# Attention and expert layer: the front unrolled, in chunks of four tiles, with one staged row per token

## The diff under test

The front's loops over batches are unrolled on every engine. A batch's work behind the attention goes in two chunks of four tiles, with a chain of squares, powers, logits, choice and places for each. The logits come from rows that are not scaled yet, and the scale follows on the logits. A token's staged row now carries (gate, token) pairs of all 16 experts, so that one row, of 288 words instead of 258, serves its four scatters, and the staging holds eight tiles instead of two. Statistics of all batches' inputs are taken at the start. The fills are dealt out anew over the batches: 6, 12, 12 and 18, most of them behind the second chunk. The gate table that was built after the tables is no longer needed.

```diff
-    ROW = D + 2
-    FILLS = 3 * (E // B)
+    ROW = D + 2 * E
+    CH = TB // 2
+    EARLY_FILLS, LATE_FILLS = (2, 2, 2, 0), (4, 10, 10, 18)
...
-        stage = sb("stage", [P, 2, TOP, ROW])
+        stage = sb("stage", [P, TB, ROW])
...
+            def send_rows(i):                           # GpSimd
+                scatter(i, 0)
+                u_power(2 * i + 1)
+                for j in range(1, 5):
+                    scatter(i, j)
+                if i + 1 < B:
+                    att_power(2 * i + 2)
+                scatter(i, 5)
+                if i + 1 < B:
+                    u_power(2 * i + 2)
+                    att_power(2 * i + 3)
+                for j in range(6, TB):
+                    scatter(i, j)
...
             def front(i):                               # TensorE
+                attend(i)
+                for p in range(2):
+                    turn_t(2 * i, p)
+                for p in range(2):
+                    route(2 * i, p)
+                if next_batch:
+                    gram_of(i + 1, range(CH))
+                ranks_of(2 * i)
...
+                for n in early_fills(i):
+                    turn_weights(n)
+                ranks_of(2 * i + 1)
                 if next_batch:
                     mixer_of(i + 1)
+                else:
+                    count_all()
+                for n in late_fills(i):
+                    turn_weights(n)
...
+            def notes_of(i, c):                         # VectorE
+                for j in HALF[c]:
+                    wait(dve, rows_sent[j], 16 * TOP * i)
+                q = 2 * i + c
+                to = stage[:, c * CH:(c + 1) * CH, D:ROW].rearrange("p j (e n) -> p j e n", n=2)
+                dve.tensor_copy(to[:, :, :, NOTE_GATE], gate_all[:, tiles_of(q), :])
+                dve.tensor_copy(to[:, :, :, NOTE_TOKEN].bitcast(I32),
+                                token[:, tiles_of(q)].unsqueeze(2).to_broadcast([P, CH, E]))
...
-                dve.tensor_copy(to[:, 1:TOP, 0:D].bitcast(F16),
-                                own.unsqueeze(1).to_broadcast([P, TOP - 1, 2 * D])).then_inc(staged, 1)
...
             def front(i):                               # VectorE
+                attention_added(i, 0)
+                t_of_x(i, 0)
+                choose(2 * i)
+                gates_of(2 * i)
+                places_of(2 * i)
+                notes_of(i, 0)
+                low_rows(i, 0)
+                attention_added(i, 1)
+                t_of_x(i, 1)
+                choose(2 * i + 1)
                 if next_batch:
+                    largest_scores(i + 1)
+                gates_of(2 * i + 1)
+                places_of(2 * i + 1)
+                if next_batch:
+                    scale_probs(i + 1)
...
+                for n in early_fills(i):
+                    low_weights(n)
+                if i + 2 < B:
+                    for n in range(2):
+                        norm_of(i + 2, n)
+                if next_batch:
+                    if i > 0:
+                        notes_of(i, 1)
+                        low_rows(i, 1)
+                    for n in late_fills(i):
+                        low_weights(n)
...
             paddings()
-            stage_rows(B - 1, last_side, 2)
             tiles_up_to = tile_sums()
-            stage_rows(B - 1, last_side, 3)
             experts_ahead(tiles_up_to)
...
             step_addresses()
-            for b in range(B):
-                mark_experts(b)
...
+            notes_of(B - 1, 1)
+            low_rows(B - 1, 1)
+            for n in late_fills(B - 1):
+                low_weights(n)
+            step_onehots()
```

More of the change, by code:

```diff
@@ L100, in moe_block, with early_fills, late_fills @@
     ROW_MAX = E * REGION
-    POWERS = 3 * B + 1
+    X_SCALE = math.sqrt((1.0 + EPS) / D) / U_SCALE
     HALF = [range(TB // 2), range(TB // 2, TB)]
-    FILLS = 3 * (E // B)
-    assert FILLS == 12 and TB == 8 and B % 2 == 0
+    EARLY_FILLS, LATE_FILLS = (2, 2, 2, 0), (4, 10, 10, 18)
+    FILLS = 3 * E
+    assert sum(EARLY_FILLS) + sum(LATE_FILLS) == FILLS and TB == 8 and B == 4
+    def early_fills(i):
+        first = sum(EARLY_FILLS[:i]) + sum(LATE_FILLS[:i])
+        return range(first, first + EARLY_FILLS[i])
+    def late_fills(i):
+        first = sum(EARLY_FILLS[:i + 1]) + sum(LATE_FILLS[:i])
+        return range(first, first + LATE_FILLS[i])
     x_dram = x.rearrange("b (p j) d -> (b p) (j d)", p=P)
@@ L492, in _, with power, x_power, att_power @@
                       allow_small_or_imprecise_dtypes=True).then_inc(consts, 1)
[L494 to L511, removed]
+            def power(to, of):
+                return pool.tensor_tensor(to, of, pow_half[:, 0:of.shape[1]], ALU.pow)
+            def x_power(n, tiles):
+                pool.wait_ge(x_var_ready, n)
+                power(x_rstd[:, tiles], x_var[:, tiles]).then_inc(x_rstd_ready, 1)
+            def att_power(q):
+                pool.wait_ge(att_var_ready, q + 1)
+                at = slice(q * CH, (q + 1) * CH)
+                power(att_rstd[:, at], att_var[:, at]).then_inc(att_rstd_ready, 1)
+            def u_power(q):
+                pool.wait_ge(u_var_ready, q + 1)
+                at = slice(q * CH, (q + 1) * CH)
+                power(u_rstd[:, at], u_var[:, at]).then_inc(u_rstd_ready, 1)
+            def scatter(i, j):
+                pool.wait_ge(staged, TB * i + j + 1)
                 apart(pool)
@@ L514, in scatter @@
                     pool.indirect_dma_start(
[L515 to L545, removed]
+                        rows, bass.IndirectOffsetOnAxis(ap=row_i[:, i % 2, j * TOP + k:j * TOP + k + 1], axis=0),
@@ new lines, in _ @@
+            x_power(1, slice(0, CH))
+            x_power(2, slice(CH, TB))
+            x_power(3, slice(TB, B * TB))
+            att_power(0)
+            u_power(0)
+            att_power(1)
+            for i in range(B):
+                send_rows(i)
+            pool.wait_ge(ffn_var_ready, 1)
+            power(ffn_rstd[:], ffn_rstd[:]).then_inc(ffn_power, 1)
+            pool.wait_ge(ffn_power, 1)
+            pool.tensor_tensor(ffn_bias[:], x_mean_neg[:], ffn_rstd[:], ALU.mult).then_inc(ffn_scales_ready, 1)
@@ L630, in mixer_out @@
                 copy(mixer.rearrange("p c d -> p (c d)"), bank[4][:, :]).then_inc(mixer_copied, 1)
[L632 to L642, removed]
@@ new lines, in x_square_of, with att_var_of @@
+            def x_square_of(i, j, n):
+                act.wait_ge(x_added, TB * i + j + 1)
+                at = slice(i * TB + j, i * TB + j + 1)
+                square(2 * TB * i + n, square_out, tile_x(i, j), u_square[:, at], scale=X_SCALE, bias=x_shift[:, at])
+            def att_var_of(q, n):
+                act.wait_ge(squared, 2 * TB * (q // 2) + n)
+                at = slice(q * CH, (q + 1) * CH)
+                act.activation(att_var[:, at], att_square[:, at], ACT.Copy, bias=EPS).then_inc(att_var_ready, 1)
@@ new lines, in u_var_of, with t_out @@
+            def u_var_of(q, n):
+                act.wait_ge(squared, 2 * TB * (q // 2) + n)
+                at = slice(q * CH, (q + 1) * CH)
+                act.activation(u_var[:, at], u_square[:, at], ACT.Copy,
+                               bias=(EPS / U_SCALE) ** 2).then_inc(u_var_ready, 1)
+            def t_out(q, p):
+                act.wait_ge(t_turned, 2 * q + p + 1)
+                wait(act, logits_done, 2 * q + p - 1)
+                copy(uT[:, p, :], bank[2 * (q % 2) + p][:, :]).then_inc(tT_copied, 1)
@@ L669, in front @@
-            def front(i, side, next_batch=True, last_batch=True):
-                def staging(j):
-                    if last_batch:
-                        high_rows(i - 1, 1 - side, j)
-                high_weights(i, 0)
-                high_weights(i, 1)
-                staging(2)
-                for j in range(TB):
-                    square(i, side, j)
-                staging(3)
-                high_weights(i, 2)
-                high_weights(i, 3)
-                for j in range(TB):
-                    square(i, side, TB + j)
-                staging(4)
+            def front(i):
+                next_batch = i + 1 < B
+                for j in range(4):
+                    att_square_of(i, j, j)
+                att_var_of(2 * i, 4)
+                for j in range(4, 6):
+                    att_square_of(i, j, j)
+                for j in range(2):
+                    x_square_of(i, j, 6 + j)
+                t_out(2 * i, 0)
+                for j in range(2, 4):
+                    x_square_of(i, j, 6 + j)
+                u_var_of(2 * i, 10)
+                t_out(2 * i, 1)
+                for j in range(6, 8):
+                    att_square_of(i, j, 4 + j)
+                att_var_of(2 * i + 1, 12)
+                exp_gates(2 * i)
+                high_rows(i, 0)
+                for j in range(4, 8):
+                    x_square_of(i, j, 8 + j)
+                u_var_of(2 * i + 1, 16)
@@ L685, in front @@
```

(228 more changed lines are left out.)

428 lines of the change are left out of this document (175 added, 253 removed).

## What the kernel has to compute

```python
q, k, v = (einsum('bse,ef->bsf', layernorm(x), W) for W in (Wq, Wk, Wv))
scores  = einsum('bes,bfs->bef', qT, kT) / sqrt(8)
att     = swapaxes(einsum('bef,bfs->bes', softmax(scores), vT), 1, 2) @ Wo
x       = x + layernorm(att)

u = layernorm(x)
t = u * rsqrt(mean(u * u) + EPS) * norm_w
vals, idx = top_k(t @ gate_w.T + gate_b, 4)
G = scatter(softmax(vals), idx)                     # [tokens, 16]
h = t @ w1[e] + b1[e]                               # per expert, 512 wide
act = min(h[::2], 7) * sigmoid(1.702 * ...) * (clip(h[1::2], -7, 7) + 1)
y = act @ w2[e] + b2[e]
out = x + layernorm(u + sum_e G[:, e] * y[e])
```

## The kernel as it stood

| what | value |
|---|---|
| median of 3 runs | 680.98 us (680.24 to 682.75) |
| profiled execution | 684.15 us, its span 682.4 us |
| TensorE busy | 535.6 us (78%) |
| GpSimd busy | 452.9 us (66%) |
| VectorE busy | 445.6 us (65%) |
| ScalarE busy | 319.0 us (47%) |
| granted TensorE clock, mean | 0.881 |

### Profiler output for the unedited kernel

The page is one execution under the profiler, slowest core; times in us unless marked ns, Lnnn a source line. Parts: engine busy times, 40 slices in busy tenths (PEclk is TensorE's granted clock), DMA queues, the critical chain, the costliest instruction groups (busy, mean ns, idle before and its releaser), DMA issues. The chain is left out here.

```text
span 682.4 us, 15113 instructions
## 1 busy us (share of the span) xinstructions
PE 535.6 (78%) x3956; PEld 459.1 (67%) x3957; DVE 445.6 (65%) x1188; ACT 319.0 (47%) x749; POOL 452.9 (66%) x367
## 2 busy tenths in 40 slices
PE   1889778688684510199999999999999999983973
PEld 0777667567473410188888888888888888872752
DVE  5226958958936764876666666766666666664566
ACT  1146346346335220135555455555555555555564
POOL 2001167667667676837887888888788787885863
PEclk9989879779766555589999999999999999997888
DMA  7891153353353356469898889999898999901784
GB/s 242 303 349 51 53 180 124 126 186 124 123 187 108 124 178 234 141 109 129 118 122 109 127 124 126 129 134 121 124 128 125 115 132 122 121 1 44 246 274 178
DMA packets 166256, 98.75 MB, mean 145 GB/s; under 512 B 117680, under 2 KB 151872, under 8 KB 166224
## 3 DMA queue, kind: packets, MB, share of 16 engines
q1 hardware_dynamic: 137040, 64.64, 40.5%
q0 software_dynamic: 29184, 33.74, 27.1%
HBM read 26.57 MB, written 54.95 MB: 119 GB/s over the span
## 5 line engine op out<-in xcount | busy, mean ns | idle before, releaser
L557 POOL DMA_INDIRECT result_sums<-wvo,notes x160 | 263.6, 1647 | 68.9 <-issue 38.2
L998 PE MATMUL bank<-area,W 128*128 128x256 f16 x1920 | 225.4, 275 | 7.9 <-DMA area<-expert_rows 7.6
L998 PEld LDWEIGHTS bank<-area,W 128*128 x1920 | 188.5, 99 | 32.6 <-issue 9.2
L514 POOL DMA_INDIRECT expert_rows<-stage,row_i x128 | 125.3, 979 | 68.8 <-issue 38.8
L1024 PE MATMUL bank<-W,area 128*128 x960 | 118.0, 273 | 5.7 <-DVE area L1414 4.9
L743 ACT ACTIVATE wvo<-bank,notes 128x256 f32<-128x256 f32 x160 | 67.1, 472 | 88.7 <-DMA result_sums<-wvo,notes 79.8
L1024 PEld LDWEIGHTS bank<-W,area 128*128 128x128 f16 x960 | 92.3, 98 | 20.5 <-issue 9.4
L1414 DVE SCALAR_TENSOR_TENSOR area<-area 128x512 f16<-128x512 f32 x80 | 55.6, 694 | 68.0 <-ACT area L750 60.3
L759 ACT ACTIVATE area<-bank,wqk 128x256 f32<-128x256 f32 x160 | 67.0, 471 | 25.0 <-PE bank L998 23.5
L497 POOL TENSOR_TENSOR rstd_both<-var_eps,pow_half 128x8 f32<-128x8 f32 (+1 forms) x21 | 30.4, 1448 | 70.0 <-DVE var_eps L1130 58.7
L1426 DVE TENSOR_SCALAR area<-bank,wqk 128x256 f32<-128x256 f32 x160 | 69.8, 477 | 2.4 <-PE bank L998 1.2
(11 more groups left out here) (164 smaller groups left out, 644.2 us busy)
## 6 DMA issues: line engine op xcount, KB each, us to landing
raw<-in_L_ffn_w SPq DMA_DIRECT2D x32, 256.0 KB, 3.1
result_sums<-zero_rows SPq DMA_DIRECT2D x2, 4096.0 KB, 20.8
W<-result_sums SPq DMA_DIRECT2D x32, 256.0 KB, 5.1
expert_rows<-zero_rows SPq DMA_DIRECT2D x17, 258.0 KB, 3.1
X<-in_L_attn_x SPq DMA_DIRECT2D x8, 512.0 KB, 4.6
raw<-in_L_ffn_w SPq DMA_DIRECT2D x32, 128.0 KB, 3.4
out<-W SPq DMA_DIRECT2D x8, 512.0 KB, 3.6
result_sums<-wvo,notes POOLq DMA_INDIRECT x160
```

Of the source, the lines that this page charges most:

```text
L514: pool.indirect_dma_start(rows, bass.IndirectOffsetOnAxis(ap=row_i[:, side, j * TOP + k:j * TOP + k + 1], axis=0), stage[:, j % 2, k, :], ...
L557: pool.indirect_dma_start(sums[c % 2], bass.IndirectOffsetOnAxis(ap=notes[:, c, r, NOTE_TOKEN:NOTE_TOKEN + 1].bitcast(U32), axis=0), y_t[: ...
L998: last = pe.matmul(to[:, f * T:(f + 1) * T], W[:, bass.ds(at + (w_part * W1PART + h * O + half * D + f * P), P)], utp[:, c, 2 * u_part + h ...
```

## Timing with the edit

Run time went up by 4.2%.

The change makes the kernel slower: 711.0 us in the median (702.5 to 716.5) against 680.6, a ratio of 1.042 (95% interval 1.037 to 1.047).

What follows compares the result with a forecast made beforehand. The bound was the start of the expert matmuls, so the front's length: last attention 198 us, chunks, tables and staging to 246, 42nd fill 268, paddings 288, first matmul 301, 12 us late; 681 + 12 = 693 us, between 662 and 708.

Steps and rivals of the forecast that it cites:

- slower was its likeliest side: Whole kernel: 693 us predicted; slower given 0.54, faster 0.36, the same 0.10.
- start of the last attention: Front, last batch: after 48 us for the first batch and 54 for the next two, attention starts near 198 us.
- from there until the remaining fills run on: Behind the last attention's start: two chunks in sequence, table steps and staging take about 48 us, to 246.
- until the paddings start (the 42nd fill): Sync queue: paddings stand behind the last expert's load, which waits for the 42nd fill, 22 us later, at 268.
- seventeen paddings: Sync queue: 28.5 us next to the scatters before; alone, with rows 12% longer, given 20 us, to 288.
- from there to the first matmul: End of the front: 13.3 us from the bias loads to the first matmul, as before the change, to 301.
- first matmul: Start of the expert matmuls: at 301 us instead of 289.2, 12 us late.
- the estimate of 54 us for each of the middle batches: Front: the two batches after the first take 54 us each, where batches came every 50.8 us before.
- priced at 1.8 us: Weight fills: 1.8 us each, from six fills at the end that took 10.8 us in the kernel before.
- 42.95: Front: first of the batch times in us read from the kernel before, whose four batches ran from 42.95 to 195.31.
- Batches of about 46 us: Front: chunks hide behind each other, 46 us a batch, 1.2 us a fill, first matmul 269, time 661; faster 0.36.

## Review

### Why the forecast had the side right and the time wrong

The forecast was 693 us, between 662 and 708, and slower was its likeliest side. The time is 711.0. Its mechanism held: the kernel's end is set by the moment of the first expert matmul, fills taken out of the waits lengthen the batches and the tail, and the paddings stand behind the load of the last expert on SyncE's queue. Three terms were too small, two of them by much, and one was too large.

| term of the sum | forecast | measured |
|---|---|---|
| start of the last attention | 198 us | 210.4 us |
| from there until the remaining fills run on | 48 | 51.9 |
| until the paddings start (the 42nd fill) | 22 | 21.4 |
| seventeen paddings | 20 | 27.8 |
| from there to the first matmul | 13 | 9.2 |
| first matmul | 301 us | 320.6 us |

The step that failed first is the estimate of 54 us for each of the middle batches, 1 and 2; they took 62.1 and 64.5. The fill had been priced at 1.8 us, near the 1.6 to 1.7 that it costs, but the price was not paid in: ten late fills were given 6 us beyond the first batch, which does four. With the late fills of these two batches moved to the end the batches took 45.4 and 48.6 us, so that a forecast of 46 plus ten fills would have been right. That the last attention came only 12 us late is luck: the first one started at 37.5 us, where the forecast went on from 42.95, and the three batches together took 172.9 us and not 156.

The second is the estimate of 20 us for the paddings. It took the scatters beside them as what had slowed them down. They took 27.8 us though the last scatter was issued 2 us before them, at 1.64 us each, against 1.68 before with smaller rows. With their loop written out the same transfers took 19.1 us: the loop on SyncE set the pace. That it did so before the change as well was not tested; the near equal times speak for it.

The term that was too large, 13 us from the paddings to the first matmul, was read from the kernel before, where SyncE had sent the b2 loads by 280.0 us and issued the first row load only at 285.9, behind the last scatter; without that wait it took 9.2.

The main cause of the measured 30 us is the order of SyncE's queue together with the fills that the change pushed out of the waits, behind the chain. Paddings that could have started at 250.8 us waited until 283.6 for the load of the last expert, which itself waits for the 42nd of 48 fills, and then stood alone ahead of the first rows. With the paddings dealt out between the last four loads, and nothing else changed, the kernel took 693.8 us: 17 of the 30 us between the medians, 14 of 28.5 by the ratios, and 17.3 of the 31.4 us at the first expert matmul. The Trainium skill, DMA: Bandwidth & Descriptors, in the section on the anatomy of one DMA (GpSimd's path), says that DMA engines do not wait on semaphores and that any such wait happens on the issuing sequencer before dispatch. The trace agrees for SyncE: the paddings were issued 33 us after they could be, behind the wait of a load.

Most of the rest are fills that nothing of the chain covers. With the paddings dealt out and fills laid into the waits of the chain as well, so that twelve instead of eighteen stood at the end, the kernel took 681.7 us, the same as before the change within 0.6%. Its first matmul came another 8.7 us earlier; the last 5.4 us at that place remained, with the b2 loads behind the last fill, and were made up by shorter steps that no run explains. So the two parts are shown, and their sum is not the whole. That four fills inside the chain of batches 1 and 2 save only half their price is read from one trace, by waits of 3.1 and 3.2 us for the PSUM banks that they share with the next batch's rows. How much of a fill's price is TensorE's granted clock, lower between these fills (0.59 in the mean) than in the chain (0.82 to 0.85), was not tested.

What was expected to be gained was within reach, and was not used. The last scatter is issued at 281.5 us after the change and at 282.6 before; with the fills of two batches out of the way it was issued at 250.5. But the first matmul, which had come 6 us behind the last scatter, now waits for paddings and fills. Batches of about 46 us, which the forecast named as the way to a faster kernel, did come about in that run (45.4 and 48.6), and the 38 fills left at the end ate it up: 711.9 us.

### What to carry to other kernels

When work is moved from the gaps of a long chain to one place behind it, price it there at its full length, piece by piece, and look at what stands behind its last piece on every queue whose order is fixed: here a store that had been ready for 33 us waited for a load that waited for that piece. Before a serial resource is relieved, look at what else would set the end without it; the scatters could be done 31 us sooner and nobody was waiting for them. And before a series of transfers is given a new time in a new place, divide its time by its count and compare with the issue's pace: equal times beside traffic and without it speak against the traffic as the limit, and the same transfers with a faster issue decide it.

### What was not expected of the hardware

A turn of a hardware loop on SyncE costs far more than its branch shows. Instructions of the paddings' loop, in the view of one line of the changed kernel (duration in ns: least, median, most):

```profile
L424 SPq FUSED_REGOPS  x17: 50/50/56, 282.5 to 310.0; - x17
L424 SPq ALU_OP  x17: 32/33/33, 284.1 to 311.5; - x17
L424 SPq COMPARE_BRANCH  x17: 40/45/50, 284.2 to 311.5; - x17
L425 SPq TENSOR_LOAD <-pad_row x17: 289/512/532, 282.6 to 310.1; - x17
```

The register load that each padding makes, in the kernel with the loop written out:

```profile
L425 SPq TENSOR_LOAD <-pad_row x17: 266/273/480, 284.7 to 303.7; - x17
L425 SPq FUSED_REGOPS  x17: 152/152/180, 285.2 to 304.0; - x17
```

Written out, a padding came every 1.12 us instead of 1.64: the turn cost 0.52 us. Counting and branch are 78 ns of it and the address 50. The largest part, 0.24 us, is the register load, which takes 273 ns written out and 512 in the loop; in the kernel before, in the same loop, it took 522. About 0.15 us lies between the records. The edit took the branch out and fixed the load's address at once, so it is not shown which of them makes the load slow. The step loads' register loads, whose addresses also come from a register, take 268 ns in the median in the changed kernel:

```profile
L440 SPq TENSOR_LOAD <-step_col x80: 260/268/592, 316.6 to 629.5; - x80
```

That speaks against the address. One such load less for each step, with the 157 ns of register work behind it, brought the step loads from 3.2 to 2.6 us apart.
